# GpSimd rounds off six of eight ternary tiles, and light experts gather and turn two tiles of rows

## The edit

`h_quant` of tiles 0 to 5 moves to GpSimd, which writes the same ring of four `hq` tiles; tiles 6 and 7 stay on VectorE. TensorE's turns and VectorE's `gated` wait on GpSimd's semaphore. In the experts, the list `UNIT_TILES` gives a unit two or three tiles; gathers, transposing transfers and the counts of their semaphores follow it, and the loops of SyncE and GpSimd over the units are written out, 16 units to a turn of the loop.

```diff
@@ -108,6 +108,21 @@
     return [min(P, n - j * P) for j in range(-(-n // P))]
+
+
+UNIT_TILES = [tiles_of(CAP)[0:len(tiles_of(width))] for width in WIDTHS]
+
+
+def tiles_until(i):
+    return sum(len(tiles) for tiles in UNIT_TILES[0:i])
+
+
+def thirds_until(i):
+    return sum(len(tiles) == UNIT_COLS for tiles in UNIT_TILES[0:i])
+
+
+ROUND_TILES, ROUND_THIRDS = tiles_until(EXPERTS), thirds_until(EXPERTS)
+assert ROUND_TILES % 2 == 0 and ROUND_THIRDS % 2 == 0 and EXPERTS == 16
 
@@ -430,18 +445,21 @@
             n = rounds_of(sp)
-            with sp.Fori(0, n) as r:
-                with sp.Fori(0, EXPERTS) as u:
-                    e = sp.value_load(order[0:1, bass.ds(u, 1)], min_val=0, max_val=EXPERTS - 1)
+            with sp.Fori(0, n * EXPERTS, EXPERTS) as u:
+                for i in range(EXPERTS):
+                    e = sp.value_load(order[0:1, i:i + 1], min_val=0, max_val=EXPERTS - 1)
                     gu = io["gate_up"][bass.ds(e, 1), :, :].rearrange("o (k p) f -> p (o k) f", p=P)
                     dn = io["down"][bass.ds(e, 1), :, :].rearrange("o (k p) c -> p (o k) c", p=P)
-                    U = r * EXPERTS + u + 1
+                    U = u + i + 1
                     sources = (gu[:, :, 0:FF], gu[:, :, FF:2 * FF], dn)
...
                     sp.nop(nofuse=True)
-                    for j, w in enumerate(ROUTED):
-                        sp.wait_ge(rows_in[j], U * 16)
+                    for j, w in enumerate(UNIT_TILES[i]):
+                        if j < 2:
+                            sp.wait_ge(rows_in[j], U * 16)
+                        else:
+                            sp.wait_ge(rows_in[j], u * ROUND_THIRDS + 16 * thirds_until(i + 1))
                         sp.nop(nofuse=True)
@@ -478,20 +496,21 @@
 
-            def gather_rows(ids):
-                for j, w in enumerate(ROUTED):
+            def gather_rows(ids, tiles):
+                for j, w in enumerate(tiles):
                     pool.indirect_dma_start(
...
 
-            def gather_next(u):
-
-                pool.wait_ge(turned_in, (u + 1) * (16 * len(ROUTED)))
+            def gather_next(r, i):
+
+                u = r * EXPERTS + i
+                pool.wait_ge(turned_in, r * (16 * ROUND_TILES) + 16 * tiles_until(i + 1))
                 pool.nop(nofuse=True)
...
                 pool.nop(nofuse=True)
-                gather_rows(slot_ids)
+                gather_rows(slot_ids, UNIT_TILES[(i + 1) % EXPERTS])
 
@@ -523,14 +542,15 @@
             pool.wait_ge(listed, 1)
-            gather_rows(lists)
+            gather_rows(lists, UNIT_TILES[0])
             pool.wait_ge(listed, 2)
             n = rounds_of(pool)
-            with pool.Fori(0, n * EXPERTS) as u:
-                gather_next(u)
-                store(u)
+            with pool.Fori(0, n) as r:
+                for i in range(EXPERTS):
+                    gather_next(r, i)
+                    store(r * EXPERTS + i)
             for j in range(UNIT_COLS):
-                pool.wait_ge(rows_in[j], n * (EXPERTS * 16) + 16)
+                pool.wait_ge(rows_in[j], n * ((EXPERTS if j < 2 else ROUND_THIRDS) * 16) + 16)
                 pool.nop(nofuse=True)
@@ -1084,11 +1104,11 @@
                 for i, width in enumerate(WIDTHS):
-                    pe.wait_ge(turned_in, (u + i + 1) * (16 * len(ROUTED)))
+                    pe.wait_ge(turned_in, u * ROUND_TILES + 16 * tiles_until(i + 1))
                     pe.nop(nofuse=True)
...
             last = n * EXPERTS + 1
-            pe.wait_ge(turned_in, n * (EXPERTS * 16 * len(ROUTED)) + 16 * len(SHARED))
+            pe.wait_ge(turned_in, n * (16 * ROUND_TILES) + 16 * len(SHARED))
             unit(last, SHARED, last_unit=True)
@@ -1802,7 +1822,7 @@
         hr_ready = sem("hr_ready")
-        hq_ready = sem("hq_ready")
+        hq_ready = [sem("hq_pool_ready"), sem("hq_ready")]
         h_turned = sem("h_turned")
@@ -1821,6 +1841,7 @@
         ACT_ZR, POOL_ZR = [0, 2], [1, 3, 4, 5, 6, 7]
+        POOL_HQ = NT - 2
 
@@ -1868,6 +1889,11 @@
                 scale_and_round(pool, nc.gpsimd, t, zr_ready[1])
+            for t in range(POOL_HQ):
+                pool.wait_ge(hr_ready, t + 1)
+                if t >= 4:
+                    pool.wait_ge(h_turned, t - 3)
+                nc.gpsimd.tensor_scalar(hq[:, t % 4, :], h[:, t % 4, :], -ROUND, -32.0, ALU.add, ALU.max).then_inc(hq_ready[0], 1)
 
@@ -1972,7 +1998,10 @@
             def turn_h(t):
-                pe.wait_ge(hq_ready, t + 1)
+                if t < POOL_HQ:
+                    pe.wait_ge(hq_ready[0], t + 1)
+                else:
+                    pe.wait_ge(hq_ready[1], t - POOL_HQ + 1)
                 if t == 0:
@@ -2094,7 +2123,7 @@
                     dve.wait_ge(h_turned, t - 3)
-                V.tensor_scalar(hq[:, t % 4, :], h[:, t % 4, :], -ROUND, -32.0, ALU.add, ALU.max).then_inc(hq_ready, 1)
+                V.tensor_scalar(hq[:, t % 4, :], h[:, t % 4, :], -ROUND, -32.0, ALU.add, ALU.max).then_inc(hq_ready[1], 1)
 
@@ -2126,6 +2155,8 @@
                 g, (c, n) = 3 * t + i, PARTS[i]
+                if t >= 4 and i == 0:
+                    dve.wait_ge(hq_ready[0], t - 3)
                 dve.wait_ge(silu_ready, g + 1)
@@ -2140,8 +2171,6 @@
                     gated(t, i)
-                    if t % 2 == 0 and t >= 2 and i >= 1:
-                        h_quant(t - 3 + i)
                     if t % 2 and i == 0:
```

## The program it belongs to

```python
def _L0_ffn_ref(...):                 # experts
    probs = softmax(x @ router_weight)
    top_vals, top_idx = jax.lax.top_k(probs, TOP_K)
    ...
    gate, up = jnp.split(jnp.einsum('th,ehi->eti', x, gate_up_proj), 2, axis=-1)
    expert_out = jnp.einsum('eti,eih->eth', jax.nn.silu(gate) * up, down_proj)
    routed = jnp.einsum('te,eth->th', aff, expert_out)
    ...
def _act_quant(x):
    scale = 127.0 / jnp.clip(jnp.max(jnp.abs(x), axis=-1, keepdims=True), EPS)
    return jnp.clip(jnp.round(x * scale), -32, 127) / scale
def _bitlinear(x, w):                 # ternary layer
    xn = _rmsnorm(x)
    return jnp.einsum('bsd,hd->bsh', _act_quant(xn), _weight_quant(w))
gate = jax.nn.silu(_bitlinear(x, w1))
up = _bitlinear(x, w2)
return _bitlinear(gate * up, w3)
```

## Where the time went without the edit

| | before |
|---|---|
| time, median of 3 | 943.09 us (942.65 to 943.36) |
| profiled execution | 942.19 us, span 940.5 us |
| TensorE busy | 908.0 us (97%), granted clock 0.998 |
| VectorE busy | 634.0 us (67%) |
| ScalarE busy | 556.0 us (59%) |
| GpSimd busy | 161.0 us (17%) |

### Profiler output for the unedited kernel

One profiled execution on the slowest core, in us unless ns is written; L12 is line 12 of the kernel. 1 busy time (PEld: TensorE's weight loads), 2 busy tenths in 40 slices (PEclk: granted clock), 3 DMA queues, 4 the chain that ended last, 5 costly groups with the idle time before them and its releaser, 6 DMA issues. The chain is left out here.

```text
span 940.5 us, 20674 instructions
## 1 busy us (share of the span) xinstructions
PE 908.0 (97%) x7713; PEld 614.2 (65%) x7713; DVE 634.0 (67%) x1223; ACT 556.0 (59%) x872; POOL 161.0 (17%) x183
## 2 busy tenths in 40 slices
PE   6998999999999999999999999999999999989997
PEld 5545545777777787786687687778764448764453
DVE  5389896556656756666665576476565986678775
ACT  3585887556656666576576576567553313234785
POOL 0000422011221120120122022022106720003000
PEclk9999999999999999999999999999999999999999
DMA  8780767469779679678879878788796610000001
GB/s 282 262 277 34 280 216 241 162 207 283 222 223 289 206 244 280 215 246 264 245 245 254 253 232 274 242 242 276 225 279 233 180 45 3 4 3 1 1 29 62
DMA packets 165600, 182.49 MB, mean 194 GB/s; under 512 B 54769, under 2 KB 133105, under 8 KB 165522
## 3 DMA queue, kind: packets, MB, share of 16 engines
q1 hardware_dynamic: 151122, 143.03, 48.8%
q0 software_dynamic: 9936, 32.12, 10.2%
q10 hardware_dynamic: 4464, 6.20, 2.0%
HBM read 155.09 MB, written 14.68 MB: 181 GB/s over the span
## 5 line engine op out<-in xcount | busy, mean ns | idle before, releaser
L1179 DVE SCALAR_TENSOR_TENSOR w_lo<-raw_first,w_hi 128x1024 f16<-128x1024 f32 x144 | 173.3, 1224 | 45.1 <-ACT w_hi L637 45.1
L922 PE MATMUL pa<-x,w_hi 128*128 128x240 f16 (+11 forms) x576 | 166.3, 289 | 1.2 <-DVE between L1186 1.0
L923 PE MATMUL pa<-x,w_hi 128*128 128x240 f16 (+11 forms) x576 | 166.3, 289 | 0.0
L923 PE MATMUL pb<-x,w_hi 128*128 128x240 f16 (+11 forms) x576 | 166.3, 289 | 0.0
L924 PE MATMUL pb<-x,w_lo 128*128 128x240 f16 (+11 forms) x576 | 166.3, 289 | 0.0
L924 PE MATMUL pa<-x,w_lo 128*128 128x240 f16 (+11 forms) x576 | 166.3, 289 | 0.0
L922 PE MATMUL pb<-x,w_hi 128*128 128x240 f16 (+11 forms) x576 | 166.3, 289 | 0.0
L637 ACT ACTIVATE w_hi<-raw_first 128x1024 f16<-128x1024 f32 x144 | 147.9, 1050 | 15.9 <-PE pt L924 12.3
L1186 DVE SCALAR_TENSOR_TENSOR between<-pb,between 128x320 f32<-128x320 f32 (+1 forms) x144 | 73.9, 513 | 105.3 <-ACT between L641 105.3
L1179 DVE SCALAR_TENSOR_TENSOR w_lo<-raw_last,w_hi 128x1024 f16<-128x1024 f32 x72 | 89.1, 1238 | 50.3 <-ACT w_hi L637 50.3
L645 ACT CAST early<-between 128x320 f16<-128x320 f32 (+1 forms) x144 | 68.5, 476 | 89.1 <-DVE between L1186 88.3
(11 more groups left out here) (328 smaller groups left out, 1629.5 us busy)
## 6 DMA issues: line engine op xcount, KB each, us to landing
raw_first<-in_gate_up SPq DMA_DIRECT2D x96, 512.0 KB, 5.7
raw_last<-in_gate_up SPq DMA_DIRECT2D x32, 512.0 KB, 4.2
raw_first<-in_down SPq DMA_DIRECT2D x32, 512.0 KB, 6.2
raw_last<-in_down SPq DMA_DIRECT2D x32, 512.0 KB, 4.2
chunks<-in_f SPq DMA_DIRECT2D x14, 704.0 KB, 6.3
slot_y<-chunks POOLq DMA_DIRECT2D x16, 512.0 KB, 3.5
raw_first<-in_sgate SPq DMA_DIRECT2D x6, 512.0 KB, 6.8
raw_first<-in_sup SPq DMA_DIRECT2D x6, 512.0 KB, 7.6
```

The costliest lines, as they stand in the source:

```text
L922: T.matmul(out, hi_a, hi_b, start=first, stop=False, **flags)
L923: T.matmul(out, hi_a, lo_b, start=False, stop=False, **flags)
L1179: V.scalar_tensor_tensor(w_lo[:, j % RING, c], raw[j % RING][:, c], W_SCALE, w_hi[:, j % RING, c], ALU.mult, ALU.subtract).then_inc(split_ ...
```

## A guess before measuring

The prediction took TensorE's matmuls to bound the expert stage and ScalarE's sum of squares to limit the ternary gain. Experts 0 plus ternary 0 to -0.1 us meant no change: 942.9 us, range 941.5 to 944.1 us.

## Timing with the edit

Slower: a run takes 0.87% more time than it did.

The changed kernel takes 951.93 us (median of 5, 950.13 to 954.46) against 943.36 us (median of 5, 942.65 to 944.09) of the kernel before, timed beside it. The ratio is 1.0087, with an interval of 1.0073 to 1.0101: slower by 0.9%. The profiled execution took 953.35 us, with a span of 951.7 us. The forecast was 942.9 us, no change, with a range up to 944.1 us.

What follows compares the result with a forecast made beforehand.

Steps and rivals of the forecast that it cites:

- The experts: Expert stage, 250 to 690 us: removed gathers and transposing transfers run beside TensorE, busy 440.00 of 440.00 us; counted 0 us.
- VectorE's relief: Ternary stage: VectorE loses six pieces, 5.3 us of work, but waits for ScalarE anyway; at most 0.1 us comes off.
- the size of GpSimd's piece: Ternary stage: GpSimd's tensor_scalar, 0.707 us for 512 columns, was put at about 1.94 us for 1408.
- The deadline: Ternary stage: tile 4, rounded by 912.27 us, is ready near 914.3 us; TensorE turns it at 915.98 us, leaving 1.7 us.
- The other side: Ternary stage, slower: GpSimd takes about 4.0 us a tile, three or four turns wait 0.4 to 0.7 us; 945.1 us; chance 0.10.

## Review

### Why the prediction was wrong

**The main cause.** GpSimd's subtraction and clip of a tile, an add and a maximum over 1408 columns, takes 4.94 us where VectorE took 0.89 us, and TensorE's six turns of those tiles wait 8.0 us for it in all. The ternary stage grows from 101.4 to 109.2 us. With the same handover to GpSimd but an instruction of 1.37 us (a multiply and an add, the clip left out), the stage is back at 101.4 us and the ratio to the kernel before is 0.9998 (0.9986 to 1.0011). The ternary half of the change alone gave 951.91 us (ratio 1.0080 to the kernel before), the whole 951.93 us (1.0087).

**The experts: right, as far as the runs can tell.** The prediction held that gathers and transposing transfers run beside a saturated TensorE, and counted nothing. The expert part alone gave a ratio of 1.0010 (0.9999 to 1.0020), so a cost of up to 0.2% isn't ruled out. The changed kernel's profiled execution entered the ternary stage 3.4 us later than the one of before, but so did a kernel whose expert stage was unchanged.

**VectorE's relief: right.** The prediction held that VectorE waits for ScalarE's silu and sum of squares after the removed pieces, so that at most 0.1 us of their 5.3 us comes off. With the short instruction, VectorE was free earlier, waited 0.61 us for the sum of squares, and the time did not move.

**The step that failed: the size of GpSimd's piece.** The prediction scaled it by the number of columns, to 1.94 us, from an instruction of 512 columns that takes 0.707 us. It took 4.94 us, 2.5 times that. The old instruction multiplies and adds; the new one adds and takes a maximum. In two kernels that had extra GpSimd instructions on spare columns, one run each, a multiply and add of 1408 columns took 1.36 us with constants, and 1.51 and 1.55 us with columns of scalars, to bf16 and to f32. An add and a maximum took 5.0 to 5.3 us, an add and an add 5.0 us, and one add alone 3.8 us. So the row that was scaled had the right engine and the right instruction name, but another pair of operations. Its output was f32 and the new one bf16; that made no difference on the spare columns. The deadline was read well: tile 4 is rounded 3.7 us before TensorE turns it. A piece of 1.94 us would have left 1.7 us of that, one of 1.37 us was in time, and one of 4.94 us was not.

**The other side was named, and priced too low.** The prediction gave slower by over 0.2% a chance of 0.10, by a piece of about 4.0 us, at 945.1 us. The mechanism is the one that came. At 4.94 us it costs more, since two pieces follow each other in 9.9 us: six turns wait, not three or four, and each for 1.1 to 1.75 us, not 0.4 to 0.7. The waits add up down the stage.

**A path that the prediction did not have.** Beside GpSimd's long piece, a VectorE multiplication of one column took 2.58 us. It takes 0.16 us in the kernel before, and also with the short GpSimd instruction. It stands in the series of scales for tile 6, which VectorE's work for tile 7 follows, so this path too comes 7.8 us late: 5.4 us from the first four waits and 2.4 us from this hold. TensorE's own path comes about as late, 7.9 us at its turn of tile 6. How much the end would gain if only one of the two were removed was not tried.

**GpSimd's rate beside a stated figure.** The Trainium skill, in the page GPSIMD Engine Reference, section 3.1 on elementwise work, gives about 1.8 cycles an element as the best case of a tight unrolled loop, and 1.03 cycles for the shortest loop bodies, at 1.2 GHz. By that, 1408 columns are an estimated 2.1 us or 1.2 us. In this case's traces the multiply and add, 1.37 us, lies between the two, and the add and maximum, 4.94 us, is over twice the larger. The measurement decides. Section 4.1 of that page of the Trainium skill calls GpSimd roughly line-rate for one input; here the piece of one input took 5.6 times VectorE's 0.888 us.

On the hold of VectorE, the traces first: the one-column multiplication of two inputs went from 0.16 to 2.58 us in the changed kernel, and a copy of 512 columns from 0.41 to 5.16 us where extra instructions ran on GpSimd. Section 1 of that page of the Trainium skill has GpSimd's memory interfaces shared with VectorE, with contention for instructions in a two-port mode or with two inputs from SBUF. The multiplication of two SBUF inputs agrees with it. So do the product of gate and up, with one of its two inputs from PSUM, which kept its 0.75 us beside GpSimd, and the row maximum of one input, which kept its 1.61 us. But the number of inputs alone doesn't settle it here: the five pieces behind the held one, each with two SBUF inputs and still beside GpSimd, took 0.16 us each, and with other extra instructions on GpSimd a piece with one input of two columns took 3.26 us instead of 0.16. No run tells in which mode the held pieces of one input ran.

### What to carry to other kernels

Scale a duration from a row only if the row has the same operations, not just the same engine and instruction name; on GpSimd here the pair of operations made a column cost 3.6 times as much (4.94 against 1.37 us). Before work is moved to an idle engine, set the new piece against the deadline of its reader, and read from the timeline whether the relieved engine was waiting for someone else anyway. And look at what runs on VectorE beside a long GpSimd piece, for one tiny instruction in a series, held by it, delays the whole series.

### What was not expected of the hardware

- GpSimd's tensor_scalar on 128 x 1408: multiply and add 1.36 to 1.55 us, add alone 3.77 us, add and add 5.0 us, add and maximum 4.94 to 5.32 us. The output type made little difference (four forms of 5.0 us, and 1.51 against 1.55 us), nor did columns instead of constants bring the time down (5.09 against 4.94 us).
- VectorE's copy of 512 columns from f32 to bf16, 0.41 us alone, took 4.31, 5.15 and 5.16 us beside those pieces. Each ended 0.3 us after a GpSimd instruction did. The seven extra instructions, which nothing waited for, made the kernel 15 us slower (959.43 us in one run, against 944.36 us), with TensorE waiting 13.6 us for VectorE's `h`.
- After the longest of those waits, 7.4 us, TensorE's granted clock was 0.50 from 876.9 to 882 us, the lower of its two levels (1.2 GHz), and 1.00 from 866 to 869 us, before it. A part of 384 columns, 0.82 us in the kernel before, took 1.46 us there. The row, in the view by stretch:

```profile
876.90:882.00 5.10, 5.10 (x21) 2.65 (x22) 3.83 (x5) 2.35 (x4) 5.02 (x2) 0.50 0.00 0
```
